# Matmuls of ones ahead of the first tiles, later key evictions, and a later load of the second key weights

**Profiler page.** One profiled execution on the slowest core, in us unless ns is written; L12 is line 12 of the kernel. 1 busy time (PEld: TensorE's weight loads), 2 busy tenths in 40 slices (PEclk: granted clock), 3 DMA queues, 4 the chain that ended last, 5 costly groups with the idle time before them and its releaser, 6 DMA issues.

```text
span 993.6 us, 16050 instructions; the slowest of 8 cores (980.1 to 993.6 us)
## 1 busy us (share of the span) xinstructions
PE 927.5 (93%) x6296; PEld 460.3 (46%) x6296; DVE 488.6 (49%) x657; ACT 229.4 (23%) x165; POOL 71.7 (7%) x90
## 2 busy tenths in 40 slices
PE   1499899999999999999999999999999899999992
PEld 1244444466666666666544444444444344434440
DVE  3538322534333435330056776776777577674320
ACT  1536400222232210100100233333333233323310
POOL 1000100000000000000011000000000100011162
PEclk9789999999999999999999999999999999999996
DMA  9998999999999999995499975654755989949999
GB/s 238 252 275 148 149 224 217 238 265 266 276 281 290 282 295 319 288 280 133 116 177 188 167 169 122 154 140 107 149 129 128 179 158 187 196 109 174 194 159 120
DMA packets 94489, 197.23 MB, mean 198 GB/s; under 512 B 40912, under 2 KB 58576, under 8 KB 77904
## 3 DMA queue, kind: packets, MB, share of 16 engines
q0 software_dynamic: 23264, 67.67, 44.6%
q1 hardware_dynamic: 25488, 103.03, 32.5%
q10 hardware_dynamic: 45664, 25.50, 9.9%
HBM read 214.03 MB, written 36.70 MB: 252 GB/s over the span
## 4 chain that ended last, share of the span: by engine, by line
PE 79%; DMA 12%; issue 4%; DVE 2%; ACT 2%; ACTq 1%; POOLq 0%; POOL 0%; DVEq 0%; SPq 0%
PE pb L450 39%; DMA xt<-x_in 8%; PE sc L479 6%; PE pb L479 6%; PE sc L418 6%; PE pb L418 6%; DMA kpl<-scr_k 3%; PE sc L402 3%; PE pb L402 3%; PE pb L567 3%; PE sc L552 2%; PE sc L530 2%; PE sc L556 1%; PE pb L456 1%; DVE bst L782 1%
## 5 line engine op out<-in xcount | busy, mean ns | idle before, releaser
L450 PE MATMUL pb<-xnT,w 128*128 128x512 bf16 x2048 | 477.1, 381 | 0.0
L450 PEld LDWEIGHTS pb<-xnT,w 128*128 128x128 bf16 x2048 | 190.5, 98 | 223.1 <-issue 18.5
L739 ACT ACTIVATE ex<-sc 128x2048 bf16<-128x2048 f32 x64 | 120.1, 1877 | 344.3 <-PE sc L556 344.3
L907 DVE TENSOR_REDUCE mbuf<-sc 128x16 bf16<-128x2048 f32 x64 | 146.4, 2288 | 80.0 <-PE sc L530 80.0
L819 DVE TENSOR_TENSOR stage<-stage 128x1024 f32<-128x1024 f32 x64 | 78.4, 1227 | 174.6 <-DMA stage<-wq 174.6
L479 PE MATMUL sc<-w,xnT 128*128 128x256 bf16 x512 | 76.9, 273 | 0.0
L479 PE MATMUL pb<-w,xnT 128*128 128x256 bf16 x512 | 76.8, 273 | 0.0
L845 DVE SCALAR_TENSOR_TENSOR jb<-pb,fb_sb,jb 128x512 f32<-128x512 f32 x54 | 40.3, 746 | 71.4 <-PE pb L456 71.4
L373 PE MATMUL pb<-w,xnT 128*128 128x512 bf16 x256 | 63.3, 410 | 8.9 <-ACT xnT L624 5.1
L335 POOL DMA_DIRECT2D w<-wall x32 | 17.4, 542 | 604.6 <-PE pb L456 537.5
L479 PEld LDWEIGHTS sc<-w,xnT 128*128 128x128 bf16 x512 | 49.4, 98 | 20.8 <-issue 3.3
(11 more groups left out here) (73 smaller groups left out, 569.9 us busy)
## 6 DMA issues: line engine op xcount, KB each, us to landing
stage<-wq SPq DMA_DIRECT2D x64, 1024.0 KB, 13.6
w<-wall POOLq DMA_DIRECT2D x48, 1024.0 KB, 12.3
out<-jb SPq DMA_DIRECT2D x54, 256.0 KB, 6.7
jb<-xr SPq DMA_DIRECT2D x51, 256.0 KB, 6.8
xt<-x_in SPq DMA_DIRECT2D x8, 1024.0 KB, 21.2
xt<-x_in ACTq DMA_DIRECT2D x8, 1024.0 KB, 25.5
out<-att POOLq DMA_DIRECT2D x5, 1024.0 KB, 18.1
out<-att POOLq DMA_DIRECT2D x15, 256.0 KB, 14.0
```

The source lines that it names most:

```text
L450: t.matmul(bank(6 + half), ring[slot][:, i * P:(i + 1) * P], xnT[:, i * TPC + half * 512:i * TPC + (half + 1) * 512], start=(i == 0), stop ...
L739: a.activation(ex[b % 2][:], sc[:], AF.Exp, scale=QSCALE).then_inc(s_exp, 1)
L907: v.reduce_max(mbuf[tile % 2][:].rearrange("p (g i u) -> p i g u", g=4, i=8)[:, n % 8], sc[:].rearrange("p (g u e) -> p g u e", g=4, u=4), ...
```

**Starting point.**

| what | before |
|---|---|
| time, median of 3 runs | 994.66 us (993.46 to 1070.19) |
| profiled execution: its own time, span of its slowest core (core 2) | 995.18 us, 993.6 us |
| spans of the eight cores in it | 980.1 to 993.6 us |
| TensorE matmuls, busy | 927.5 us (93% of the span) |
| VectorE, ScalarE, GpSimd, busy | 488.6, 229.4, 71.7 us |
| moved by DMA | 197.23 MB, mean 198 GB/s |

**Task.**

```python
xn = _layernorm(x, axis=-1)
q = einsum('bse,edh->bsdh', xn, Wq) + bq          # 32 heads
k = repeat(einsum('bse,edh->bsdh', xn, Wk) + bk, 4)   # 8 heads
v = repeat(einsum('bse,edh->bsdh', xn, Wv) + bv, 4)
scores = einsum('bsdh,bseh->bsde', q, k) / sqrt(128)   # 128 x 128 per token
attn = softmax(scores) @ v                        # per token
y = einsum('bsd,od->bso', xn, weight) + bias + adapters
out = x + attn.reshape(...) + y
```

**Modification.** Four things are changed. The load of the fifth weight slot (`wall[4]`) waits for the eighth x tile instead of the seventh. TensorE multiplies a tile of ones by ones into PSUM bank 7, 68 times ahead of the first transposes and 8, 4 and 8 times between the next steps; nobody reads these products. The first key products of tiles 0 to 2 are put into another order: the second slot's come in between the transposes. VectorE evicts the keys of tiles 0 and 1 after it has normalised the fifth tile, instead of after the fourth, and ScalarE's stores of them follow.

```diff
             for s in range(4):
                 g.dma_start(out=ring[s][:], in_=wall[s]).then_inc(s_w[s], 16)
-            g.wait_ge(s_xl[0], 48)
-            g.wait_ge(s_xr[0], 48)
-            g.dma_start(out=ring[4][:], in_=wall[4]).then_inc(s_w[4], 16)
             g.wait_ge(s_xl[1], 48)
             g.wait_ge(s_xr[1], 48)
+            g.dma_start(out=ring[4][:], in_=wall[4]).then_inc(s_w[4], 16)
             g.dma_start(out=ring[5][:], in_=wall[5]).then_inc(s_w[5], 16)
...
-            for tt in range(3):
-                transposes(tt)
-                first_keys(tt, 0)
-            for s in range(1, 4):
+            def warm_up(count):
+                for _ in range(count):
+                    t.matmul(bank(7), ones[:], ones[:].unsqueeze(1).broadcast_to([P, 4, P]), start=True, stop=True)
+            t.wait_ge(s_const, 1)
+            warm_up(68)
+            transposes(0)
+            warm_up(8)
+            first_keys(0, 0)
+            warm_up(4)
+            transposes(1)
+            warm_up(8)
+            first_keys(1, 0)
+            first_keys(0, 1)
+            transposes(2)
+            first_keys(1, 1)
+            first_keys(2, 0)
+            first_keys(2, 1)
+            for s in range(2, 4):
                 for tt in range(3):
                     first_keys(tt, s)
...
# ScalarE
-                if tt == 3:
-                    kq_store(0)
-                if tt >= 3:
+                if tt == 4:
+                    for e in range(3):
+                        kq_store(e)
+                elif tt > 4:
                     kq_store(tt - 2)
...
# VectorE
-                if tt == 3:
-                    key_evac(0)
-                if tt >= 3:
+                if tt == 4:
+                    for e in range(3):
+                        key_evac(e)
+                elif tt > 4:
                     key_evac(tt - 2)
```

**Estimate beforehand.** It took x loads, not TensorE, to bound the kernel where the change acts. The later weight load was to save 4.3 + 1.7 = 6.0 us, less 1 for two extra evictions: 5 us, giving 989.5 us (981 to 999).

**After the run.** Run time went up by 5.0%.

| what | before | after |
|---|---|---|
| time, median of 5 runs (lowest to highest) | 994.66 us (993.46 to 1070.19) | 1047.05 us (1042.86 to 1128.08) |
| ratio to before, 95% interval | | 1.0502 [1.0471, 1.0533] |
| profiled execution: its own time, span of its slowest core | 995.18, 993.6 us | 1042.86, 1041.3 us |
| spans of the eight cores in it | 980.1 to 993.6 us | 981.2 to 1041.3 us |

A forecast was written before the change was run, and what follows sets the result against it.

The forecast's parts named there:

- the end of the sum: Start of the second keys, about 122.7 us; TensorE hardly idles from the last tile's keys on, so no later waits counted.
- The other side that I named: Small stores hold the last x tile to near 106 us; fifth slot lands at about 128 us: about 1000 us.
- The earlier second keys: Last tile's transposes and keys: 4.3 us idle gone, 1.7 us from faster products, 1 allowed for evictions: 5 us gain.
- That the start passes to the end nearly whole: From the second keys, about 122.7 us, to the end: their gain or loss, forecast as 5 us gain, passes nearly whole.
- The terms that I put at zero: Tiles 0 to 2: warm products and new order gain 0, as TensorE then waits for the fifth tile; moved evictions 0.
- The moved evictions: At the fifth tile, which waits for its load and not for VectorE: gain 0.

**Why the prediction was wrong.**

**The main cause.** I forecast 989.5 us (981 to 999); it took 1047.05, 5% longer than before. The load of the fifth weight slot, which now waits for the last x tile, goes out together with the sixth slot's, just ahead of a 4 KB store of the query biases that consists of 1,024 pieces of 4 bytes. On core 2 these pieces went about one for one with packets of 7 KB of the loads, and the store took 65 to 77 us on six of the eight cores, instead of 11 to 22 us before. A store of keys stands behind it in the same queue, the buffer of that store is needed for the eviction of the last tile's keys, and that eviction frees the PSUM bank for the second keys (the products with the second half of the key weights): TensorE waits 34 to 47 us on these six cores. It is shown: the moved load alone in the old kernel gave a ratio of 1.0420 [1.0347, 1.0494] and such waits on all cores; taking it back out of the changed kernel gave 1.0045 [0.9984, 1.0107]; and with everything in place, but the small store in 128 pieces instead of 1,024, the ratio was 1.0003 [0.9961, 1.0045] and the wait was gone.

**The step that failed** was the end of the sum: I stopped it at the start of the second keys, taking it that TensorE hardly idles from there on and that what the start gains passes to the end. That put every wait behind that point at nothing; 34 to 47 us stood there. Of the transfers I asked only whether the last x tile and the moved weight slot land in time, and both did: no core waited for the fifth slot in the changed kernel. I did not ask what else uses the DMA engines between 80 and 120 us, and what is waiting for that. The profile of the kernel before showed the small store (20.9 us for 4 KB) and the key store behind it (21.5 us, in some 9 us before its buffer was wanted), and the code showed that an eviction waits for it. A transfer that was harmless only because it met a pause in the other queues has no term in a sum of waits, since there is no wait yet.

**The other side that I named**, that the small stores hold back the last x tile, so that the moved slot comes late (about 1000 us), was wrong in its direction: the tile came early (the weight loads behind it went out at 86 to 91 us, not near 106), and the loads held back the small stores.

**The earlier second keys**, for which I forecast 5 us, came. Their start ranged over the cores from 114.1 to 125.6 us before and from 114.8 to 121.3 us after. On core 2, whose rows I used, only 1.3 us were left, because TensorE stood still for 3.85 us in the middle of the last transposes, for nothing that the profile shows; without that stop it would have been 5.1 us. The moved load is what brings them: with it taken back out of the changed kernel the second keys began at 116.9 to 128.9 us, with it alone in the old kernel at 114.4 to 120.1 us. The cores that had begun early before gained nothing (0.9 to 3.6 us later). The load is 1,024 KB, not the 2 MB that I wrote.

**That the start passes to the end nearly whole** failed in a second, smaller way. With the small store in 128 pieces all cores began the second keys at 117.6 to 119.6 us, and the kernel still took as long as before: four cores took 8 us longer from there to the end than the other four, and three of them stopped 5.2 to 8.4 us for small loads at the start of the attention. The slowest core of the changed kernel has the same stop, 13.9 us. In the kernel before, too, one core of each neighbouring pair is 8 to 11 us longer than the other, so the lead that the late cores won at the start was lost again; why is open.

**The terms that I put at zero held.** The matmuls of ones and the new order raised the clock in the first 50 us (from 25 to 50 us core 2 was granted 1.00 of it instead of 0.76, and eight products took 1.89 instead of 3.23 us), and the second keys began no earlier for it: 114.4 to 120.1 us without them, with the moved load alone. The moved evictions cost nothing that the runs can resolve.

**What to carry to other kernels.**

Before a large load is moved, list every small transfer in the stretch where it will land, with its number of pieces, and follow what waits for each and for what stands behind it in its queue. The store of 1,024 tiny pieces took here about as long as that many large packets of another queue; write such a store in fewer pieces, or out of the way of transfers that someone waits for.

**What the runs showed of the hardware.**

On core 2 of the changed kernel packets of 4 bytes and packets of 7 KB went about one for one (1,110 against 1,096 in 75 us), and the count of pieces, not the bytes, went with the time: the same 4 KB took 65 to 77 us on six cores in 1,024 pieces and 9.1 to 16.0 us in 128. It did not matter whether the other queue was the weights' or the query weights': with the later weight loads held back it was 128 packets against 128 in 6 us. In a pause of the other queues 1,357 packets passed in 6 us.

One thing stays open. From 96 to 100 us core 2 of the kernel before moved only 31 GB/s with its DMA engines 64% busy. Its own 4-byte pieces are not the reason in that stretch: one packet under 512 bytes passed in it, against 1,095 from 100 to 106 us. Whether the stores of other cores are, no run here shows.
